# Attention loop of a four-layer kernel: geometry products on the row halves of the array, another order of the engines, distances, squares and scaled logs on GpSimd

## What was changed

The array's rows are split in two halves, `SIDES`, each with 64 of the 128 rows of the geometry. A unit of the geometry is no longer four heads with all columns but eight heads (`PAIR`) with one half of the columns; a pair of banks `psG[0]`, `psG[1]` is filled by products that alternate between the row halves. A batch's `spin` is copied by GpSimd to a fixed place first, as are the tables for the distances. Buffers of the weights grow from one unit to one pair, three auxiliary banks take the place of two with two for the maxima, and the lists of all engines get a new order; the scores are started before their maxima are ready, and `less_maxima` adds these later. GpSimd makes `distance`, `square` and `log_cycles`. The preparation lays its tables out by quarters of the batches.

```diff
+SIDES = 2
+GN = P // (NG * SIDES)
+PAIR = 2 * HG
+QUARTERS = 4
...
-    psG, psV = bank("psG"), bank("psV")
-    psM = [bank("psM0"), bank("psM1")]
+    psV = bank("psV")
+    psG = [scope.enter_context(nc.psum_tensor(f"psG{z}", [P, PAIR, P // SIDES], F32)) for z in range(SIDES)]
     psS = [bank("psS0"), bank("psS1")]
-    aux = [bank("aux0"), bank("aux1")]
+    aux = [bank("aux0"), bank("aux1"), bank("aux2")]
+    psM = [[aux[0], aux[1]], [aux[2], aux[1]]]
...
+            def distance(g, par):
...
+                nc.gpsimd.tensor_copy(place_now[:], places[:, g]).then_inc(place_ready, 1)
+                pool.wait_ge(place_ready, g - 1)
+                gated()
+                for n in range(NG):
+                    ins = nc.gpsimd.tensor_scalar(arg[:, par, n], place_now[:, 0:P], place_now[:, P + n:P + n + 1],
+                                                  place_now[:, P + NG + n:P + NG + n + 1], ALU.add, ALU.mult)
+                ins.then_inc(dist_ready, 1)
+            def square(g, par):
...
+                nc.gpsimd.tensor_tensor(arg[:, par], arg[:, par], arg[:, par], ALU.mult).then_inc(square_ready, 1)
+            def log_cycles(g, par):
...
+                nc.gpsimd.tensor_scalar(turns[:, par], arg[:, par], CYCLES, 0.0, ALU.mult,
+                                        ALU.add).then_inc(turns_ready, 1)
+            def spin_of(g, par):
...
+                nc.gpsimd.tensor_copy(spin_now[:, par], spin[:, g]).then_inc(spin_ready, 1)
...
+            def slots(b, par, quarter):
+                if par == 0 and made(b + 2):
+                    if known(b, 0):
+                        distance(b + 2, 0)
+                    distance(b + 3, 1)
+                    square(b + 2, 0)
+                elif par == 1 and made(b + 1):
+                    log_cycles(b + 1, 0)
+                    if made(b + 3):
+                        distance(b + 3, 0)
+                if par == 0 and made(b + 2):
+                    square(b + 3, 1)
+                low_gprob(b, 0)
+                low_gprob(b, 1)
+                if not known(b, B - 1):
+                    spin_of(b + 1, 1 - par)
                 if par == 0:
                     low_emb(b + 1, 1)
-                for u in range(UN):
-                    if u == 3 and par == 1 and made(b + 1):
-                        low_emb(b + 1, 0)
-                    low_gprob(b, u)
...
+                elif made(b + 1):
+                    log_cycles(b + 2, 1)
+                low_gprob(b, 2)
+                low_gprob(b, 3)
+                if par == 1 and made(b + 1):
+                    low_emb(b + 1, 0)
...
+            def less_maxima(b, pair):
                 for odd in range(2):
+                    pe.wait_ge(negmax_ready, UN * b + 2 * pair + odd + 1)
...
-            def geometry(b, par, half, u):
-                mm_(psG[:], spin[:, b], unit(spun[:, half], u), start=True, stop=False, skip_group_check=True)
+            def geometry(b, par, quarter, pair):
+                def of_pair(a):
+                    return a[:, PAIR * pair:PAIR * pair + PAIR].rearrange("p (j o) n -> p o j n", o=2)
+                for z in range(SIDES):
+                    rows = slice(z * P // SIDES, (z + 1) * P // SIDES)
+                    mm_(psG[z][:], spin_now[rows, par], of_pair(spun[rows, quarter]), start=True, stop=False,
+                        skip_group_check=True)
                 for g in range(NG):
                     for e_part, w_part in ((0, 0), (0, 1), (1, 0)):
-                        mm = mm_(psG[:, :, GN * g:GN * g + GN], emb2[:, par, e_part, g],
-                                 unit(kron2[:, w_part], u), start=False,
-                                 stop=(g == NG - 1 and e_part == 1), skip_group_check=True)
-                mm.then_inc(geo_psum, 1)
+                        end = g == NG - 1 and e_part == 1
+                        for z in range(SIDES):
+                            rows = slice(z * P // SIDES, (z + 1) * P // SIDES)
+                            mm = mm_(psG[z][:, :, GN * g:GN * g + GN], emb2[rows, par, e_part, g],
+                                     of_pair(kron2[rows, w_part]), start=False, stop=end, skip_group_check=True)
+                            if end:
+                                mm.then_inc(geo_psum, 1)
...
             def wait_pv(b, u):
                 pe.wait_ge(v_ready, 2 * b + u // 2 + 1)
-                pe.wait_ge(gplo_ready, UN * b + u + 1)
+                pe.wait_ge(gplo_ready, UN * b + 2 * (u // 2) + 2)
                 after(pe, att_ready, UN * b + u)
...
```

More of the change, by code:

```diff
@@ L81, in over_batches @@
 def over_batches(eng, slots):
[L84 to L87, removed]
+    for b in range(QB):
+        slots(b, b % 2, 0)
+    for quarter in range(1, QUARTERS - 1):
+        with eng.Fori(0, QB // 2) as i:
             for k in range(2):
-                slots(2 * i + (2 + 6 * half + k), k, half)
-    for b in range(B - 2, B):
-        slots(b, b % 2, 1)
+                slots(2 * i + (QB * quarter + k), k, quarter)
+    for b in range(B - QB, B):
+        slots(b, b % 2, QUARTERS - 1)
 def known(b, value):
@@ L211, in attention_phases @@
     with ExitStack() as loop:
-        attention_loop(nc, T, sb, loop, x_sb, ctxT2, identb, ident, bnst, mv, later, steps, **buf)
+        attention_loop(nc, T, sb, loop, x_sb, ctxT2, identb, ident, bnst, mv, later, steps, places, **buf)
 def prepare_phase(nc, T, sb, scope, x_sb, ctx_sb, ctxT2, ident, identb, bnst, mv, rstd, steps,
@@ L250, in prepare_phase @@
     sizes = sb("sizes", [P, B, TERMS], F32, scope)
[L251 to L255, removed]
+    angle = sb("angle", [P, QUARTERS * P], F32, scope)
+    turned = sb("turned", [P, QUARTERS * P], F32, scope)
+    rounds = sb("rounds", [P, QUARTERS * P], F32, scope)
+    spin_hi = sb("spin_hi", [P, QUARTERS * P], F16, scope)
+    spin2 = sb("spin2", [P, QUARTERS * P], F16, scope)
     wgh = sb("wgh", [H0, 9], F32, scope)
-    wgk = sb("wgk", [H0, 4, GN], F32, scope)
+    wgk = sb("wgk", [H0, SIDES, 2, 2, GN], F32, scope)
     wide = sb("wide", [H0, 2, TERMS], F32, scope)
@@ L457, in _ @@
             pool.wait_ge(spin2_ready, 1)
[L458 to L461, removed]
+            order.add(g.tensor_tensor(spin[:].rearrange("p (j q) m -> p j q m", j=QUARTERS),
+                                      spin2[:].rearrange("p (j m) -> p j m", j=QUARTERS).unsqueeze(2)
+                                      .to_broadcast([P, QUARTERS, QB, P]),
+                                      batch4[:].unsqueeze(1).unsqueeze(3).to_broadcast([P, QUARTERS, QB, P]),
+                                      ALU.mult))
         @block.vector
@@ L509, in _ @@
             for k in range(2):
-                order.add(v.tensor_copy(wgk[:, 2 * k:2 * k + 2], wgh[:, 4 * k:4 * k + 2].unsqueeze(2)
-                                        .to_broadcast([H0, 2, GN])))
+                order.add(v.tensor_copy(wgk[:, :, :, k], wgh[:, 4 * k:4 * k + 2].unsqueeze(1).unsqueeze(3)
+                                        .to_broadcast([H0, SIDES, 2, GN])))
             order.sync()
@@ L516, in _ @@
             dve.wait_ge(picked_psum, 1)
-            order.add(v.tensor_reduce(shift[:], ident[:, P // 2:], AX.X, ALU.add))
+            order.add(v.tensor_reduce(shift[:], ident[:].rearrange("p (y a n) -> p a y n", a=2, n=GN)[:, 1],
+                                      AX.XY, ALU.add))
             order.then(v.tensor_tensor(picked[:], picks, kind2[:].unsqueeze(1).to_broadcast([P, NG * B * 2, 2]),
@@ L522, in _ @@
             order.then(v.tensor_reduce(own[:].rearrange("p g b u -> p (g b u)"), picked[:], AX.X, ALU.add))
-            order.add(v.tensor_copy(alpha[:, 0:B], own[:, :, :, 0].rearrange("p g b -> p b g")))
+            order.add(v.tensor_scalar(alpha[:, 0:B], own[:, :, :, 0].rearrange("p g b -> p b g"), -1.0, None, ALU.mult))
             order.add(v.tensor_scalar(least2[:], shift[:], 1e-3, None, ALU.mult))
@@ L546, in _ @@
             order.add(v.tensor_reduce(batch8[:], ident[:].rearrange("p (q c) -> p q c", c=TERMS), AX.X, ALU.add))
+            order.add(v.tensor_reduce(batch4[:], ident[:].rearrange("p (z q c) -> p q z c", z=SIDES, c=TERMS),
+                                      AX.XY, ALU.add))
             order.add(v.tensor_reduce(delta32[:], ident[:].rearrange("p (d n) -> p n d", n=GN), AX.X, ALU.add))
@@ L700, in spun_product @@
                 for k in range(2):
[L701 to L704, removed]
+                    for z in range(SIDES):
+                        rows = slice(z * P // SIDES, (z + 1) * P // SIDES)
+                        mm = nc.tensor.matmul(psB[rows, c % 4].rearrange("p j (h n) -> p j h n", h=2)[:, :, k],
+                                              mixer[rows, 2 * c + k, QB * z:QB * z + QB].rearrange("p q c -> p (q c)"),
+                                              spin2[rows].rearrange("p (j m) -> p j m", j=QUARTERS)[:, :, rows],
+                                              start=(k == 0), stop=(k == 1), skip_group_check=True)
```

(163 more changed lines are left out.)

214 lines of the change are left out of this document (106 added, 108 removed).

## The computation

```python
delta_x = log(clip(abs((cx - cx.T) / w), 0.001)); delta_y = ...      # also delta_w, delta_h: logs of ratios
mul = 100.0 * stack([delta_x, delta_y, delta_w, delta_h])            # [b, n, m, 4]
emb = concatenate([sin(mul), cos(mul)], -1)                          # [b, n, m, 8]
g = relu(einsum('bnmd,hd->bhnm', emb, Wg) + bg)                      # [b, 16 heads, n, m]
q = queries @ Wq.T + bq; k = keys @ Wk.T + bk; v = values @ Wv.T + bv  # 16 heads of 64
a = einsum('bhqd,bhkd->bhqk', q, k) / sqrt(64)
mn = softmax(log(clip(g, 1e-06)) + a, -1)
x = x + einsum('bhqk,bhkd->bqhd', mn, v).reshape(b, n, 1024) @ Wo.T + bo
...                                                                  # three more layers
```

## Baseline

| What | Value |
| --- | --- |
| Median of three runs | 562.4 us |
| Profiled execution: its own time, its span | 565.22 us, 563.5 us |
| TensorE busy | 459.6 us (82%) |
| VectorE busy | 414.9 us (74%) |
| ScalarE busy | 379.7 us (67%) |
| GpSimd busy | 228.9 us (41%) |
| Mean granted TensorE clock | 0.855 |

### One profiled run, no edit

One profiled execution on the slowest core, in us unless ns is written; L12 is line 12 of the kernel. 1 busy time (PEld: TensorE's weight loads), 2 busy tenths in 40 slices (PEclk: granted clock), 3 DMA queues, 4 the chain that ended last, 5 costly groups with the idle time before them and its releaser, 6 DMA issues. The chain is left out here.

```text
span 563.5 us, 15066 instructions
## 1 busy us (share of the span) xinstructions
PE 459.6 (82%) x5685; PEld 343.4 (61%) x5685; DVE 414.9 (74%) x1000; ACT 379.7 (67%) x704; POOL 228.9 (41%) x213
## 2 busy tenths in 40 slices
PE   6346779999999999999999976455498814999997
PEld 5245668887888888788888763134154413466665
DVE  7975667877787888877877859886367577766665
ACT  3675478788877878888788447764387824755453
POOL 3640443424333332423424223103599940366562
PEclk9668889999999999999999996575555555999999
DMA  7303400000000000000000005202300000000001
GB/s 206 101 0 74 93 3 2 2 3 0 0 0 0 0 2 2 2 0 0 0 0 1 2 1 83 33 1 63 65 2 2 3 0 1 1 1 20 20 1 39
DMA packets 19240, 11.67 MB, mean 21 GB/s; under 512 B 10065, under 2 KB 17129, under 8 KB 19193
## 3 DMA queue, kind: packets, MB, share of 16 engines
q1 hardware_dynamic: 18220, 10.07, 7.8%
q0 software_dynamic: 384, 0.60, 0.5%
q10 hardware_dynamic: 588, 0.36, 0.2%
HBM read 6.64 MB, written 1.05 MB: 14 GB/s over the span
## 5 line engine op out<-in xcount | busy, mean ns | idle before, releaser
L824 POOL TENSOR_TENSOR gprob<-gprob 128x512 f16<-128x512 f32 x64 | 74.8, 1168 | 140.9 <-ACT gprob L1045 140.9
L1141 DVE SCALAR_TENSOR_TENSOR gprob<-psG,prob 128x512 f32<-128x512 f32 x64 | 44.0, 688 | 20.5 <-ACT prob L1079 13.2
L1045 ACT CAST gprob<-gprob 128x512 f16<-128x512 f32 x64 | 39.6, 619 | 23.8 <-DVE gprob L1141 23.8
L903 PEld LDWEIGHTS psG<-kron,emb 128*128 128x128 f16 x768 | 49.4, 99 | 9.4 <-issue 0.5
L903 PE MATMUL psG<-kron,emb 128*128 128x128 f16 x768 | 54.6, 222 | 0.0
L1134 DVE TENSOR_REDUCE negmax<-psM 128x4 bf16<-128x512 f32 x64 | 43.6, 683 | 11.8 <-PE psM L881 11.8
L2120 POOL TENSOR_TENSOR inter<-inter 128x512 f16<-128x512 f32 x30 | 34.8, 1160 | 23.7 <-ACT inter L2172 23.7
L1079 ACT ACTIVATE prob<-psS 128x512 f32<-128x512 f32 x64 | 34.6, 593 | 13.7 <-PE psS L895 13.6
L891 PE MATMUL psS<-qT,kT 64*128 64x128 f32 x512 | 37.2, 284 | 5.6 <-ACT qT L1027 4.0
L1027 ACT ACTIVATE qT<-aux,biasT 128x128 f32<-128x128 f32 x128 | 36.5, 367 | 7.7 <-PE aux L859 7.7
L2165 ACT ACTIVATE act_g<-psEG 128x512 f32<-128x512 f32 x32 | 19.1, 597 | 30.7 <-PE psEU L2287 30.2
(11 more groups left out here) (363 smaller groups left out, 1196.6 us busy)
## 6 DMA issues: line engine op xcount, KB each, us to landing
kS<-ctxT SPq DMA_DIRECT2D x24, 64.0 KB, 2.3
out_dram<-x_sb SPq DMA_DIRECT2D x4, 256.0 KB, 2.3
qS<-qT SPq DMA_DIRECT2D x12, 64.0 KB, 2.8
raw<-in_L_xattn_Wq_dram SPq DMA_DIRECT2D x1, 512.0 KB, 10.4
raw<-in_L_xattn_Wk_dram SPq DMA_DIRECT2D x1, 512.0 KB, 6.8
raw<-in_L_xattn_Wv_dram SPq DMA_DIRECT2D x1, 512.0 KB, 6.9
raw<-in_L_xattn_Wo_dram SPq DMA_DIRECT2D x1, 512.0 KB, 6.4
w<-in_L_ffn_w_dram SPq DMA_DIRECT2D x2, 256.0 KB, 2.9
```

What stands on the lines that cost most here:

```text
L824: nc.gpsimd.tensor_tensor(gprob2[:, u % 2, 1], gprob[:, u % 2], gprob2[:, u % 2, 0], ALU.subtract).then_inc(gplo_ready, 1)
L903: mm = mm_(psG[:, :, GN * g:GN * g + GN], emb2[:, par, e_part, g], unit(kron2[:, w_part], u), start=False, stop=(g == NG - 1 and e_part == ...
L1045: nc.scalar.copy(gprob2[:, u % 2, 0], gprob[:, u % 2]).then_inc(gphi_ready, 1)
L1141: v.scalar_tensor_tensor(out=flat(gprob[:, u % 2]), in0=flat(psG[:]), scalar=1e-6 * G_UP, in1=flat(prob[:, u % 2]), op0=ALU.max, op1=ALU.m ...
```

## Forecast, written ahead of the run

TensorE, busy 27.27 of 28 us in the attention loop, was taken as the bound; 1.8 us saved per batch, about 29 us over 16 batches, led to 532 us, between 511 and 557 us.

## Timing with the edit

Run time went down by 7.8%.

| | before | after |
| --- | --- | --- |
| Median | 562.68 us (4 runs, 561.15 to 565.31) | 518.99 us (4 runs, 518.34 to 520.33) |
| Ratio, 95% interval | | 0.9222 (0.9199 to 0.9244) |
| First to last opening product of the geometry | 267.2 us | 220.1 us |

The changed kernel is 43.7 us faster by the medians. The two profiled executions lie 46.4 us apart by their spans (563.5 and 517.1 us), since the one of before is among the longest of its kernel. The page of the changed kernel, its first lines: busy us, share of the span, instructions.

The account below looks back on a forecast made before the run.

Parts of the forecast that it names:

- Two halves run at once, with a step of 0.026 us and not 0.055 us: Distance and angle products on alternating 64-row halves: 64 steps a batch cost 1.7 us instead of 3.5 us.
- These 1.8 us lie on the path, since TensorE has nearly no idle time: 29 us.: Attention loop: the 1.8 us saved per batch on TensorE shorten the kernel by about 29 us over 16 batches.
- The new order decides how much of the 1.8 us is kept; it could also close some small gaps.: Lists of all engines: their order decides how much of 1.8 us is kept; more early products could close small gaps.
- GpSimd gains about 4 us a batch and stands at 10.5 us; VectorE and ScalarE fall to about 12.3 us.: GpSimd takes distances, a square and a scaled log; in a 14.8 us batch no engine passes TensorE, all come close.
- The other side: GpSimd's new work stands in front of its low halves, and the products with the values wait.: GpSimd's new work, slower than priced, delays the weights' low halves; TensorE idles, about 575 us; slower by over 1%: 0.10.
- Its clock drops: Within the slower case: TensorE, idling while the products with the values wait, loses clock; the kernel takes about 575 us.

## Afterwards

### Why the prediction was right, and where it fell short

**The main cause.** The attention loop got 47.1 us shorter from its first to its last opening product of the geometry (267.2 to 220.1 us); a batch in its middle fell from 17.0 to 14.1 us. Of these 2.8 us, 1.7 us are the geometry, whose products now run on two row halves at once, and about 1.1 us are waits of TensorE that are gone, as estimated below. The halves pay nearly in full only in the new lists of all engines, with their buffers. With the halves issued one after the other and the elementwise work given back, so that new lists and buffers alone were left, the kernel took 545.4 us against 563.7 us: 18.4 us. With the halves at once added to that it took 530.4 us (15.0 us more), with GpSimd's work added instead 538.2 us (7.1 us more), with both 519.0 us (26.4 us more). In the old lists, half the geometry's columns left out, as a stand-in for the halves, took it only to 554.1 us, and with GpSimd's new work added, at one place of its list, to 561.9 us. A batch in the middle of the loop tells the same: 16.1 us with lists and buffers alone, 15.2 us with the halves and 15.3 us with GpSimd's work added, 14.1 us with both; in the old lists 16.4 and 17.4 us.

- *Two halves run at once, with a step of 0.026 us and not 0.055 us* from one 128-column product to the next. Right: 24 products on alternating halves take 0.83 us, a step of 0.027 us; issued half after half, a step is 0.055 us. The geometry of a batch fell from 3.56 to 1.87 us, 1.7 us against the 1.8 forecast. The Trainium skill, on "TensorEngine Tiling (Array Packing)" under "Theoretical Speedup", gives up to 2x for a dimension of 64 or less. The trace agrees: the step halved.
- *These 1.8 us lie on the path, since TensorE has nearly no idle time: 29 us.* This step failed for the kernel before. TensorE was busy for 27.27 of 28 us there, yet leaving out half the geometry's columns, 1.8 us of a batch, took 9.9 us off and not 29; TensorE then sat idle for 1.8 to 2.4 of 28 us, waiting mainly for VectorE. The busy share counted modelled tails that cover short waits: a projection that takes 0.67 us where the next group follows at once took 0.95 us from its start to the next group's, with only 0.12 us idle on TensorE's record. How much was hidden can be estimated. In the changed kernel with its halves one after the other TensorE has no wait on the list, and a batch takes 15.3 us; the kernel before has the same columns and 0.5 us more of geometry, as nothing there overlaps, so some 15.8 us of work in a batch of 17.0 us. About 1.2 us of a batch were waits, where TensorE's record has 0.4 us idle. The list of the weight loads' waits, 10.7 us in 168 us, comes to 1.1 us of a batch. In the new lists the halves do nearly what was forecast: taking them back costs 19.2 us, and that with three products of a half still overlapping the other.
- *The new order decides how much of the 1.8 us is kept; it could also close some small gaps.* The sum gave the order nothing. Here lies the mis-sized term: lists and buffers alone bring up to 18.4 us. That is an upper bound for them, since the halves issued one after the other still overlap by three products; the loop's two pairs took 3.0 us of a batch where no overlap at all would be 3.5 us, at most 8 us over 16 batches. So by this estimate some 10 to 18 us are theirs. Which of a third auxiliary bank, two geometry banks, buffers of a pair, the early start of the scores or the lists themselves brings how much stays open.
- *GpSimd gains about 4 us a batch and stands at 10.5 us; VectorE and ScalarE fall to about 12.3 us.* Right in size: GpSimd gains 4.0 us and stands at 9.8 us, VectorE at 12.3 us and ScalarE at 12.6 us. The rows themselves give a little else: 18.4 us of distances in 12 batches are 1.5 us of a batch, not 1.4, and ScalarE's 22.12 of 28 us less the two moves would be 11.8 us. But the sum gave the relief of VectorE and ScalarE no time, as work off the path. It is worth 11.4 us in the changed kernel: given back, VectorE does distances ahead of its maxima, TensorE's next projection waits for these to be read, and TensorE is idle for 1.4 to 1.8 of 28 us, where it was for 0.4.
- *The other side: GpSimd's new work stands in front of its low halves, and the products with the values wait.* It did not happen in the changed kernel, where TensorE's waits for the low halves are 0.6 us in all from 100 to 280 us. In the old lists it did: a product with the values started 1.6 us late, right behind a low half that had queued behind squares. The mechanism was real; that the larger buffers and the new lists keep it away fits both traces, but was not tried by itself. *Its clock drops*: from 88 to 268 us the granted clock was 1.00 in every kernel, also where TensorE was busy for only 23.8 of 28 us. In the loop's first 30 us it fell in five of the eight kernels: to a mean of 0.57 from 58 to 62 us before the change, and to 0.71 from 78 to 82 us after it, where TensorE had just been idle for 1.5 and 2.0 us.

TensorE's wait for a low half in the changed kernel, from 100 to 280 us (total us, times, longest):

```profile
PE psV L1005 <- POOL gprob L852: 0.6, 1, 0.6
```

The forecast of 532 us, 511 to 557 us, held the 519.0 us; the gain of 43.7 us was forecast as 30 us, by a sum that gave all of it to the halves. That the number fell in the range is in part luck: in the old lists the halves' 29 us would have been about 10, and the lists, the buffers and GpSimd's work, which the sum had at nothing, made up for it.

### What to carry to other kernels

An engine that the profile shows as 97% busy may still be waiting: read its list from start to start, read the weight loads' waits beside it, and test the claim by leaving work out; here half of the geometry's 3.5 us a batch gave a third of its price. In this kernel a cheaper stage paid nearly in full only where the lists and buffers behind it let the next group start at once, so shortening a stage and reordering its neighbours belong in one change. After such a change look again: here TensorE, ScalarE and VectorE stand within 1.6 us of each other in a batch of 14.1 us, and 8 of 12 angle products left out gave only 4.3 us more.

### What the runs showed of the hardware

VectorE's scaled rounding of 512 columns takes 0.42 us by itself and up to 1.38 us when GpSimd is in a subtraction, and that pair of subtractions takes longer too. Timeline of the changed kernel, the two engines:

```profile
186.84 0.42 DVE L1275 TENSOR_SCALAR whole<-arg 128x512 f32<-128x512 f32 x1
...
190.81 2.67 POOL L852 TENSOR_TENSOR gprob<-gprob 128x512 f16<-128x512 f32 x2 [1.07 <-ACT gprob L1148]
...
191.09 1.38 DVE L1275 TENSOR_SCALAR whole<-arg 128x512 f32<-128x512 f32 x1
...
197.92 2.28 POOL L852 TENSOR_TENSOR gprob<-gprob 128x512 f16<-128x512 f32 x2 [3.49 <-ACT gprob L1148]
```

GpSimd starts first, VectorE's 0.42 us end 1.38 us after they were begun, and the two low halves take 0.39 us more than the pair at 197.92. The Trainium skill, "SBUF — State Buffer", under "Who interferes with whom", says that GpSimd's ports are VectorE's second pair, and that an instruction which issues first holds them to its end when VectorE runs in a mode with two ports, as `tensor_scalar` can. These rows agree: a subtraction takes 1.16 us alone, so the first would end at 191.97 us, and VectorE's rounding ends 0.50 us later, at 192.47 us. Over the loop the rounding's median is 0.90 us (12 of them), against 0.42 us in the kernel before; with GpSimd's new work given back it is 0.90 us as well, so the moved work is not the cause. What that costs in the end was not tried.

A matmul on one row half can start before earlier ones on the other half: with the halves issued one after the other, the second half's opening product started at 188.61 us, the tenth to twelfth angle products of the first half at 188.66 us and later.
